# 96 of list 1's 400 columns sent to their slots by indirect DMA, the other 304 dealt by matmuls in steps written out

### Which function is being tuned?

```python
edge_index = jnp.stack([src, dst])            # list 1: key src, other end dst
x = x + gnn(layernorm(x), edge_index, ...)    # two layers gt_layer
x = x + ffn(layernorm(x), ..., ffn_edges)     # list 2, 32,768 edges

def gt_layer(edge_index, embeds, qT, kT, vT, ln_s, ln_b):
    rows, cols = edge_index
    q = embeds[rows] @ qT; k = embeds[cols] @ kT; v = embeds[cols] @ vT   # 8 heads of 16
    expAtt = exp(clip(einsum('ehd,ehd->eh', q, k), -10, 10))
    att = expAtt / (segment_sum(expAtt, rows)[rows] + 1e-8)
    agg = segment_sum(att[..., None] * v, rows)
    return layernorm(agg + embeds) * ln_s + ln_b
```

### What does the change do?

96 columns (12,000 edges of 50,000) no longer take part in the matmuls. A DRAM table `slot_tab` with one pair of numbers for each slot is cleared; VectorE works out the slot number of each of these edges and lays out its pair; GpSimd issues 96 indirect DMAs, one for each column, each scattering 125 pairs of 8 bytes; four semaphores in turn let 16 of them be open at a time. SyncE waits for them all and reads the table back, and VectorE adds it to the PSUM banks when it reads the slots. The remaining 38 steps are written out on TensorE, VectorE and ScalarE in place of the loop. A semaphore of the read-back of x is shared with that of its load.

```diff
-    RD = 10
+    SCATTERED = 96
...
+    STEPS1 = (J1 - SCATTERED) // U
...
+    slot_tab = nc.dram_tensor("slot_tab", (128 * T1, 2), f32, kind="Internal").ap()
...
+        slots_, sent, sent_to = parts(region_v, 2 * T1, 2 * SCATTERED, SCATTERED)
...
# SyncE
+            sp.wait_ge(s_empty, 1)
+            sp.dma_start(slot_tab.rearrange("(p t) d -> p t d", p=128), slots_).then_inc(s_cleared, 16)
             for lo, hi in HALVES:
                 sp.dma_start(X[lo:hi, :, :], node(x)[lo:hi, :, :]).then_inc(s_x, 16)
...
+            for r in range(RING):
+                sp.wait_ge(s_scattered[r], 16 * SCATTERED // RING)
+            sp.dma_start(slots_, slot_tab.rearrange("(p t) d -> p t d", p=128)).then_inc(s_slots, 16)
...
# GpSimd
+            pool.wait_ge(s_cleared, 16)
+            pool.wait_ge(s_sent_to, 1)
+            pool.sem_inc(s_held_pool, 1)
+            for k in range(SCATTERED):
+                if k % G == 0 and k >= RING * G:
+                    pool.wait_ge(s_scattered[k // G % RING], 16 * G * (k // G // RING))
+                    pool.sem_inc(s_held_pool, 1)
+                nc.gpsimd.indirect_dma_start(
+                    out=slot_tab, out_offset=bass.IndirectOffsetOnAxis(ap=sent_to[:, k:k + 1], axis=0),
+                    in_=sent[:, k, :], in_offset=None,
+                ).then_inc(s_scattered[k // G % RING], 16)
...
# ScalarE (TensorE and VectorE alike)
-            with act.Fori(0, J1 // (RD * U)) as it:
-                for r in range(RD):
...
+            for step in range(STEPS1):
...
# VectorE, first of all
+            v.memset(slots_[:, :, :], 0.0).then_inc(s_empty, 1)
...
# VectorE, keep_slots
+                if i == 0:
+                    dve.wait_ge(s_slots, 16)
+                    own.did(v.scalar_tensor_tensor(idx[i][:, 0:T], bank(banks[0])[:, 0:T], float(MID), slots_[:, :, 0], ALU.add, ALU.add))
+                    own.did(v.scalar_tensor_tensor(loc[i][:, 0:T], bank(banks[1])[:, 0:T], -1.0, slots_[:, :, 1], ALU.add, ALU.add))
+                    return
...
# VectorE, ahead of the steps
+            own.did(v.scalar_tensor_tensor(sent_to[:, :], lane[0][:, J1 - SCATTERED:], float(T1), tcol[0][:, J1 - SCATTERED:], ALU.mult, ALU.add))
+            own.did(v.tensor_copy(sent[:, :, 0], other_end[0][:, J1 - SCATTERED:]))
+            own.did(v.tensor_copy(sent[:, :, 1], part_of[0][:, J1 - SCATTERED:]))
+            own.wait()
+            dve.sem_inc(s_sent_to, 1)
```

More of the change, by code:

```diff
@@ L65, in graph_block_kernel @@
     assert NPART * DG <= SLOT and R2 == RING and T2 % CW % 8 == 0 and T1 <= 512
-    assert N == NP * NT and J1 % (RD * U) == 0
+    assert N == NP * NT and (J1 - SCATTERED) % U == 0 and SCATTERED % (G * RING) == 0
+    STEPS1 = (J1 - SCATTERED) // U
     node = lambda ap: ap.rearrange("(p t) d -> p t d", t=NT)
@@ L199, in graph_block_kernel @@
         prod = region_a[:, behind + CH * DM:behind + CH * DM + G * D].rearrange("p (j d) -> p j d", j=G)
+        slots_, sent, sent_to = parts(region_v, 2 * T1, 2 * SCATTERED, SCATTERED)
+        slots_ = slots_.rearrange("p (t d) -> p t d", d=2)
+        sent = sent[0:P1, :].rearrange("p (j d) -> p j d", d=2)
+        sent_to = sent_to[0:P1, :].bitcast(i32)
         logit = sb("logit", [128, G, H])
@@ L258, in graph_block_kernel @@
         s_lists, s_x, s_w, s_w12 = sem("s_lists"), sem("s_x"), sem("s_w"), sem("s_w12")
-        s_iota, s_x_tab, s_x_back = sem("s_iota"), sem("s_x_tab"), sem("s_x_back")
+        s_iota, s_x_tab = sem("s_iota"), sem("s_x_tab")
         s_const = sem("s_const")
+        s_empty, s_cleared, s_sent_to, s_slots = sem("s_empty"), sem("s_cleared"), sem("s_sent_to"), sem("s_slots")
+        s_scattered = [sem(f"s_scattered{r}") for r in range(RING)]
         s_phase = sem("s_phase")
         s_b1 = sem("s_b1")
-        s_held_dve, s_held_pool, s_held_pe = sem("s_held_dve"), sem("s_held_pool"), sem("s_held_pe")
+        s_held_dve, s_held_pool = sem("s_held_dve"), sem("s_held_pool")
         s_dve = sem("s_dve")
@@ L386, in _ @@
                     for lo, hi in HALVES:
-                        sp.dma_start(X[lo:hi, :, :], node(x_tab)[lo:hi, :, :]).then_inc(s_x_back, 16)
+                        sp.dma_start(X[lo:hi, :, :], node(x_tab)[lo:hi, :, :]).then_inc(s_x, 16)
             sp.wait_ge(GS["msg"], NC)
@@ L488, in node_stage @@
                             nc.scalar.copy(flat(hn[:, ds(tile(c, k), 1), 0:NF]), bank(2 + k % 2)[0:NP, 0:NF]).then_inc(s["hc"], 1)
-            with act.Fori(0, J1 // (RD * U)) as it:
-                for r in range(RD):
[L492 to L499, removed]
+            for step in range(STEPS1):
+                par = step % 2
+                act.wait_ge(D_[0]["lane"], step + 1)
+                for u in range(U):
+                    last = nc.scalar.activation(hot_part[0:P1, par, u, :], at_lane[0:P1, par, :, u], ACT.Copy,
+                                                scale=part_of[0][:, step * U + u:step * U + u + 1])
+                    if u % (U // 2) == U // 2 - 1:
+                        last.then_inc(D_[0]["part"], 1)
             def deal_beside(it, r):
@@ L727, in _ @@
             open_slots(slots1)
[L728 to L731, removed]
+            for step in range(STEPS1):
+                par = step % 2
+                deal_step(0, slots1, hot_other[0:P1, par, :, :], hot_part[0:P1, par, :, :], hotT[0:P1, par, :, 0:T1], step, 2)
             close_slots(0, slots1)
@@ L976, in _ @@
             places(0)
[L978 to L990, removed]
+            own.did(v.scalar_tensor_tensor(sent_to[:, :], lane[0][:, J1 - SCATTERED:], float(T1), tcol[0][:, J1 - SCATTERED:], ALU.mult, ALU.add))
[3 more added lines that the diff above has]
+            dve.sem_inc(s_sent_to, 1)
+            for step in range(STEPS1):
+                par = step % 2
+                dve.wait_ge(D_[0]["dealt"], step + 1)
+                hot_lanes(0, at_lane[0:P1, par, :, :], lane_of[0:P1, :, :], step)
+                for u in range(U // 2):
+                    hot_tiles(0, hotT[0:P1, par, u, 0:T1], step, u)
+                hot_others(0, hot_other[0:P1, par, :, :], at_lane[0:P1, par, :, :], step)
+                for u in range(U // 2, U):
+                    last = hot_tiles(0, hotT[0:P1, par, u, 0:T1], step, u)
+                last.then_inc(D_[0]["hot"], 1)
             keep_slots(0, (0, 1))
@@ L1435, in _ @@
             own.wait()
-            dve.wait_ge(s_x_back, LANDED)
+            dve.wait_ge(s_x, 2 * LANDED)
             o = Count(dve, MS["own"])
```

### Where does the old version spend its time?

How to read it: one execution, slowest core, us unless ns; L and a number is a source line. 1 busy time by engine, 2 the same in 40 slices (tenths; PEclk the granted TensorE clock), 3 DMA queues, 4 the chain that set the end, 5 groups by cost and what they waited for, 6 DMA issues and landing times. The chain is left out here.

```text
span 2296.9 us, 37748 instructions
## 1 busy us (share of the span) xinstructions
PE 1541.7 (67%) x9434; PEld 1311.3 (57%) x9435; DVE 1759.2 (77%) x4271; ACT 859.1 (37%) x2398; POOL 1149.4 (50%) x1119
## 2 busy tenths in 40 slices
PE   0599465776666676366666666663699899898870
PEld 0355244666566676335556555653489888887760
DVE  8999837888878888756666677666659999997568
ACT  0699333333333333141111111111257776663320
POOL 0000003777777777127777777771047777770000
PEclk9999776777979777687777677775579999998555
DMA  4000002333333333223333333335101221126213
GB/s 89 1 0 0 0 25 73 101 100 99 100 100 98 98 98 99 28 88 101 97 101 99 102 98 100 101 100 109 56 17 35 44 44 35 35 44 161 58 31 115
DMA packets 67393, 165.54 MB, mean 72 GB/s; under 512 B 21250, under 2 KB 30452, under 8 KB 66975
## 3 DMA queue, kind: packets, MB, share of 16 engines
q0 software_dynamic: 48896, 111.99, 18.9%
q1 hardware_dynamic: 17558, 48.46, 7.5%
q10 hardware_dynamic: 770, 3.20, 0.4%
HBM read 137.72 MB, written 25.85 MB: 71 GB/s over the span
## 5 line engine op out<-in xcount | busy, mean ns | idle before, releaser
L405 POOL DMA_INDIRECT region_k<-kv_tab,idx x832 | 854.5, 1027 | 707.6 <-SPq L285 454.8
L711 PE MATMUL PS<-ident,region_x 128*125 128x128 bf16 x848 | 113.5, 269 | 391.9 <-DVE region_x L1122 391.8
L1166 DVE TENSOR_TENSOR region_a<-PS,region_k 128x512 f32<-128x512 f32 x208 | 143.7, 691 | 260.9 <-DMA region_k<-kv_tab,idx 162.8
L711 PEld LDWEIGHTS PS<-ident,region_x 128*125 128x125 bf16 x848 | 82.4, 166 | 440.9 <-DVE region_x L1122 440.2
L421 POOL DMA_INDIRECT region_c<-gate_tab,idx x280 | 288.5, 1030 | 85.2 <-issue 70.6
L745 PE MATMUL PS<-region_c,region_v 125*128 x1680 | 322.0, 353 | 0.5 <-ACT region_v L521 0.5
L720 PE MATMUL PS<-region_v,region_x 128*125 128x136 f32 x1664 | 318.3, 353 | 0.0
L720 PEld LDWEIGHTS PS<-region_v,region_x 128*125 128x125 f32 x1664 | 300.7, 260 | 0.0
L530 ACT ACTIVATE region_v<-att 128x32 f32<-128x32 f32 x208 | 47.7, 229 | 648.5 <-DVE att L1174 648.5
L745 PEld LDWEIGHTS PS<-region_c,region_v 125*128 125x128 f32 x1680 | 284.5, 255 | 0.8 <-issue 0.8
L1140 DVE TENSOR_TENSOR region_x<-PS,region_x 125x136 f32 x832 | 242.5, 291 | 20.2 <-PE PS L720 9.8
(11 more groups left out here) (230 smaller groups left out, 2496.4 us busy)
## 6 DMA issues: line engine op xcount, KB each, us to landing
region_k<-kv_tab,idx POOLq DMA_INDIRECT x832
expert_tab<-region_k SPq DMA_DIRECT2D x25, 448.0 KB
region_a<-expert_tab SPq DMA_DIRECT2D x13, 448.0 KB
kv_tab<-region_b SPq DMA_DIRECT2D x10, 560.0 KB
region_c<-gate_tab,idx POOLq DMA_INDIRECT x280, 2.4
region_x<-in_x SPq DMA_DIRECT2D x1, 2800.0 KB
x_tab<-region_x SPq DMA_DIRECT2D x5, 560.0 KB
region_x<-x_tab SPq DMA_DIRECT2D x1, 2800.0 KB
```

Of the source, the lines that this page charges most:

```text
L405: nc.gpsimd.indirect_dma_start(out=kv[:, g % RB1, j, :], out_offset=None, in_=kv_tab, in_offset=bass.IndirectOffsetOnAxis(ap=idx[0][:, g * ...
L711: last = nc.tensor.transpose(bank16(par)[0:S_.shape[2], j * 128:(j + 1) * 128], S_[:, j, :], ident16[:, :])
L1166: o.did(v.tensor_tensor(prod[:, :, :], bank(2 + par).rearrange("p (j d) -> p j d", j=G), kv[:, rb, :, 0:D], ALU.mult))
```

### How long did it take before?

| what | value |
|---|---|
| time, median of three runs | 2296.51 us |
| the profiled execution's own time | 2298.67 us |
| its span in the trace | 2296.9 us |
| busy over the span: TensorE, VectorE, ScalarE, GpSimd | 1541.7, 1759.2, 859.1, 1149.4 us |
| window 160 to 180 us: TensorE, VectorE, ScalarE, GpSimd busy | 19.11, 19.07, 20.00, 0.00 us |
| granted TensorE clock in that window | 1.00 |
| `hot_part` activations on ScalarE | 400, 168.2 us busy, 0.9 us idle before them |

### What happened to the run time?

The edit hardly moved the run time (-0.44%).

The changed kernel takes 2285.33 us, the median of six runs (2281.28 to 2288.28); the kernel before took 2296.75 us in the runs beside it. The ratio is 0.9956, with a 95% interval of 0.9946 to 0.9966: 10 us faster, give or take 2. The profiled execution took 2285.35 us and has a span of 2283.5 us.

A forecast was written before the change was run, and what follows sets the result against it. The read of list 1's slots was taken to wait for the scatter: 77 DMAs near 205 us, 19 more in 24 us, then landing and read-back, near 234 us. That is 19 us sooner: 2278 us, range 2252 to 2314.

The forecast's parts named there:

- The matmuls would be done about 43 us sooner: List 1's matmul stage: 42 us from removed steps plus some 3 us from writing out, less some 2 us of additions.
- The loop's seams: List 1's step loop: writing the steps out should save some 3 us at its four seams.
- The 2 us for the small operations and the dearer read: Three small VectorE operations and a slightly dearer read of the slots, with an early clearing store: some 2 us added together.
- the steps, put at 3.4 us beside the DMAs: List 1's remaining matmul steps: each was expected to last 3.4 us, with two indirect DMAs beside it.
- The 12 steps saved: List 1's matmul stage: 12 steps removed at 3.50 us each, 42 us.
- Two DMAs a step: The scatter beside VectorE's steps: two indirect DMAs per 3.4 us step, 77 by the time VectorE is done, near 205 us.
- a product of two tensors holds a DMA up: Read from one earlier DMA of 1.33 us, ending at 607.88 us just where VectorE's 16-bit product ended; two such products a step.
- The other 19 would take 24 us: The scatter left when VectorE is done: 19 DMAs in 24 us; undisturbed, one takes 0.94 us plus 0.30 us of issue.
- Landing and read-back: Behind the last scattering DMA: landing takes 2.4 us and the table's read-back about as much.
- The read of the slots near 234 us: End of list 1's stage: slots read near 234 us, 19 us sooner than before, giving 2278 us.
- The way to a slower kernel, one DMA a step: Back-to-back products and compares pass one DMA a step; 58 remain, slots read near 282 us, kernel 2326 us; slower 0.25.

### Why the kernel got 10 us faster, and where the prediction was right and wrong

The main cause: the slots of list 1, for which everything behind waits, are read 11.0 us sooner; 7.4 us of that come with the writing out of the steps alone, and the scatter, with the 12 steps that it replaces, adds 3.6 us. It adds so little because it isn't done when the matmul steps end: these end 41 us sooner, and the rest of the scatter is paid behind them. Beside VectorE's 16-bit work an indirect DMA is issued only every 1.72 us in most cases, two a step; 19 of the 96 are left when VectorE stops at 208.77 us, they take till 237.0 us, and landing and read-back bring the first read of the slots to 241.84 us, against 252.86 us before. With the same 38 steps and the last 20 DMAs left out, the slots are read at 209.78 us and the kernel takes 2253.57 us: the last 20 DMAs cost 32 us of the 43 that fewer and written-out steps are worth (some 2 us of the 32 are steps that ended sooner in that execution). With 80 columns scattered, where the two end together, the slots are read at 220.12 us and the ratio to the kernel before, run beside it on another chip, is 0.9842.

How much of the 10 us is the scatter's, the time of the whole kernel doesn't tell. With the steps written out and nothing scattered the ratio is 0.9955 (0.9938 to 0.9971), and with the whole change 0.9956 (0.9946 to 0.9966). The stages behind blur what the read of the slots shows: from the first fetch of the two edge stages to the last it was 1187.3 us before, 1179.6 with the writing out alone and 1181.6 with the whole change, in one execution of each, and why was not tried.

Point by point, with what the prediction said:

- The matmuls would be done about 43 us sooner, near 210 us: they ended at 211.52 us, 41 us sooner. The sum came out near by luck, of terms that didn't. The loop's seams were put at 3 us; written out without a scatter the slots were read 7.4 us sooner, 6.4 us of which are the table that ScalarE no longer loads in each turn (five loads of 1.28 us). The 2 us for the small operations and the dearer read didn't come: the first step began at 74.09 us, against 73.75 without a scatter, and the read took 0.59 us as before. And the steps, put at 3.4 us beside the DMAs, went at (205.24 - 74.09) / 37 = 3.54 us, against 3.36 us written out without the scatter: the DMAs slow the compares, four of which took 1.21 us in place of 1.03. The 12 steps saved are worth 12 x 3.36 = 40.3 us, the writing out 7.4, and the slower steps take back 37 x 0.18 = 6.7: 41 us.
- Two DMAs a step, and 77 by the time VectorE is done: right, 77 it was. The reason given, that a product of two tensors holds a DMA up, fits the rows: a DMA that began with 0.35 us of a product left took 1.42 us, with 0.59 us left 1.66 us, and behind VectorE's end 1.19 us. The first two ended 1.07 us behind the product's end, not with it as in the row that the forecast was read from. With 128 pairs in a DMA, which alone takes 0.96 us, the same 0.59 us made it 1.43 us, and it was 1.73 us from one to the next: the pace is VectorE's. But products aren't needed for it. With one-tensor operations in their place there were still two DMAs a step, of 1.28 to 1.55 us, which the prediction had no term for.
- The other 19 would take 24 us: they took 28.0 us, from 209.00 to 237.02 us. The term was mis-sized: 1.24 us a DMA was read from gathers with 128 lanes, and these have 125 lanes and go 1.49 us apart. A gather of the same pairs takes 1.21 us, so the direction isn't the reason; with 128 pairs the distance is 1.26 us.
- Landing and read-back, 2.4 us each, 4.8 us: 237.02 to 241.84 us, right as a sum, by luck. From the end of the last issue to SyncE's read-back it was 1.5 us (238.53), and from there 3.3 us to the read of the slots.
- The read of the slots near 234 us: it was 241.84 us, later by the 3.8 us by which VectorE's steps ended behind 205 us and 4.0 us of dearer DMAs behind them. So the kernel came out at 2285.33 us and not at 2278, inside the range, and gained 10 us where 19 were forecast.
- The way to a slower kernel, one DMA a step, did not come: VectorE let one through in every half step.

The Trainium skill says of this, on the page "SBUF — State Buffer", section "Who interferes with whom", that GpSimd and VectorE share a pair of ports, that a one-tensor operation of VectorE in a two-port mode takes the pair for the whole instruction, and that the other side is blocked meanwhile, whoever comes second. The traces agree that both sides wait (a DMA 1.42 us for 1.19, four compares 1.21 us for 1.03), and that one-tensor operations alone do it (1.28 to 1.55 us); they do not show which port it is. The page takes products of two tensors to hold up only GpSimd's reads, and infers that they leave the issuing of DMAs alone. Here the rows say otherwise, and they decide: the issue of an indirect DMA grew by the same 0.24 us by which more of a product was still to come (1.42 us with 0.35 us left, 1.66 us with 0.59). Which reads or writes of the issue wait stays open.

### What carries over to other kernels?

Work moved to an idle engine is paid on the path by what is left of it when the others are done, so price it at the pace that it has beside them, not alone, and choose the share at which both end together: here the slots were read at 220.12 us with 80 columns and at 241.84 us with 96, and the ratio was 0.9842 and 0.9956, each to the kernel before on the chip of its own runs. Take the price of a DMA from one of the same shape, in its number of lanes too. And where a change also rewrites a loop, time the rewriting alone before you credit the rest.

### What did the runs show of the hardware that was not expected?

Three lanes more made a DMA cheaper: 125 pairs of 8 bytes took 1.19 us to issue, 128 pairs 0.96 us. The DMA engines feel it far more than GpSimd. The queue of the indirect DMAs from 76 to 200 us (packets, MB, share of 16 engines' time), in the changed kernel and then with 128 pairs:

```profile
q0 software_dynamic: 2272, 0.15, 7.1%
```
```profile
q0 software_dynamic: 2336, 0.08, 1.5%
```

About as many packets took 7.1% of the engines' time with 125 pairs and 1.5% with 128, and moved 0.15 MB against 0.08. The Trainium skill, page "DMA: Bandwidth & Descriptors", section "Why a DMA increments its semaphore by 16 and not by 1", says that a DMA is spread over the largest number of engines up to 16 that divides its slowest dimension: by that 128 lanes go to 16 engines and 125 to 5, an estimate from the page. The rows show that the number of lanes matters, not how many engines took part.
